# An adaLN transformer block on one core: second quad's weights staged in the prologue, Wo in two halves, norm pieces moved to the end of a step, bias products moved to ScalarE

**Profile.** The page is one execution under the profiler, slowest core; times in us unless marked ns, Lnnn a source line. Parts: engine busy times, 40 slices in busy tenths (PEclk is TensorE's granted clock), DMA queues, the critical chain, the costliest instruction groups (busy, mean ns, idle before and its releaser), DMA issues.

```text
span 923.1 us, 15910 instructions
## 1 busy us (share of the span) xinstructions
PE 779.6 (84%) x4808; PEld 462.7 (50%) x4808; DVE 667.8 (72%) x1235; ACT 565.7 (61%) x1280; POOL 555.3 (60%) x454
## 2 busy tenths in 40 slices
PE   7455876899978898899999796999998887998966
PEld 5123543566644553566654443666644544665522
DVE  4289696898978685789853785888835875896535
ACT  3263764777763676677752675777733784875336
POOL 1374666678862556888851647878834648886005
PEclk9877999899998999899999999999999999999988
DMA  5632241232320220322210112232211112221000
GB/s 206 193 98 64 58 114 35 71 91 58 70 69 1 47 47 12 92 59 66 56 42 23 36 35 64 55 69 58 59 24 34 36 24 77 61 63 30 1 1 23
DMA packets 31828, 53.51 MB, mean 58 GB/s; under 512 B 5248, under 2 KB 8320, under 8 KB 31744
## 3 DMA queue, kind: packets, MB, share of 16 engines
q1 hardware_dynamic: 31744, 52.48, 22.1%
HBM read 16.81 MB, written 2.10 MB: 20 GB/s over the span
## 4 chain that ended last, share of the span: by engine, by line
PE 47%; issue 19%; POOL 17%; DVE 8%; ACT 7%; DMA 1%; POOLq 0%; ACTq 0%; DVEq 0%; SPq 0%
PE q_bank L940 9%; PE t_bank L940 8%; PE k_bank L940 8%; PE ctx_bank L940 7%; POOL rotated L464 6%; PE s_bank L940 6%; PE t_bank L1000 5%; POOL rotated L467 4%; POOL q_split L481 2%; ACT arena L643 1%; ACT s_bank L571 1%; DVE pT_split L731 1%; PE t_bank L960 1%; DVE arena L697 1%; DVE prob L723 1%
## 5 line engine op out<-in xcount | busy, mean ns | idle before, releaser
L464 POOL TENSOR_TENSOR rotated<-swapped,cos_sin 128x512 f32<-128x512 f32 x128 | 164.8, 1288 | 21.2 <-DMA swapped<-biased 21.2
L467 POOL TENSOR_TENSOR rotated<-rotated,turned 128x512 f32<-128x512 f32 x128 | 169.6, 1325 | 10.0
L481 POOL TENSOR_TENSOR k_split<-rotated,k_split 128x512 f16<-128x512 f32 x64 | 73.9, 1155 | 144.0 <-ACT k_split L565 144.0
L1000 PE MATMUL t_bank<-ident,prob 128*128 128x128 f32 x640 | 102.0, 290 | 56.9 <-DVE pT_split L731 36.2
L552 ACT ACTIVATE pT_split<-t_bank 128x512 f16<-128x512 f32 (+1 forms) x192 | 93.7, 522 | 75.6 <-PE t_bank L1000 75.6
L731 DVE TENSOR_TENSOR pT_split<-t_bank,pT_split 128x512 f16<-128x512 f32 (+1 forms) x192 | 108.9, 594 | 37.2 <-ACT pT_split L552 34.9
L571 ACT ACTIVATE s_bank<-s_bank,neg_max 128x512 f32<-128x512 f32 (+3 forms) x256 | 128.5, 502 | 2.4 <-DVE neg_max L737 1.3
L940 PE MATMUL s_bank<-k_split,q_split 128*128 128x512 f16 (+3 forms) x768 | 129.2, 305 | 0.0
L723 DVE TENSOR_SCALAR prob<-s_bank,row_rcp 128x512 f32<-128x512 f32 (+3 forms) x256 | 123.3, 544 | 2.3
L1000 PEld LDWEIGHTS t_bank<-ident,prob 128*128 128x128 f32 x640 | 72.0, 146 | 94.8 <-DVE pT_split L731 40.1
L940 PE MATMUL ctx_bank<-pT_split,v_split 128*128 128x512 f16 (+3 forms) x768 | 118.5, 306 | 0.0
(11 more groups left out here) (126 smaller groups left out, 1205.3 us busy)
## 6 DMA issues: line engine op xcount, KB each, us to landing
swapped<-biased SPq DMA_DIRECT2D x256, 128.0 KB, 2.3
residual<-in_wqkvT SPq DMA_DIRECT2D x9, 512.0 KB, 5.3
x_in<-in_xT SPq DMA_DIRECT2D x4, 512.0 KB, 4.4
arena<-in_woT SPq DMA_DIRECT2D x1, 2048.0 KB, 12.8
residual<-in_xT SPq DMA_DIRECT2D x4, 512.0 KB, 5.0
out_T<-residual SPq DMA_DIRECT2D x8, 256.0 KB, 2.0
arena<-in_wqkvT SPq DMA_DIRECT2D x3, 512.0 KB, 7.5
residual<-in_wmod SPq DMA_DIRECT2D x1, 1024.0 KB, 10.1
```

Of the source, the lines that this page charges most:

```text
L464: nc.gpsimd.tensor_tensor(rotated[:, i], swapped[:, i], cos_sin[:, 1], ALU.mult).then_inc(rope_sin, 1)
L467: nc.gpsimd.tensor_tensor(rotated[:, i], rotated[:, i], turned[:, i], ALU.add).then_inc(rope_done, 1)
L481: nc.gpsimd.tensor_tensor(to[:, o, 1], rotated[:, i], to[:, o, 0], ALU.subtract).then_inc(low, 1)
L1000: last = nc.tensor.transpose(bank[:, o:o + P], prob[:, (j + 1) % 2, of:of + P], ident[:, :])
```

**Old kernel.**

- timed runs, median of 3 (lowest to highest): 925.77 us (925.24 to 930.0)
- profiled execution: its time, its span: 924.95 us, 923.1 us
- TensorE matmul busy: 779.6 us (84%)
- VectorE busy: 667.8 us (72%)
- ScalarE busy: 565.7 us (61%)
- GpSimd busy: 555.3 us (60%)
- mean granted TensorE clock: 0.949 of full

**Computes.**

```python
# x: 4 batches x 512 positions x 256 features, 16 heads of 128; f32
mod = (silu(c) @ wmod).reshape(4, 6, 1, 256)          # sa, ca, ga, sb, cb, gb
ga, gb = (2 * (g >= 0) - 1) * maximum(abs(g), 0.25)   # for each of the two
h = layernorm(x) * (1 + ca) + sa
q, k, v = heads(h @ Wq.T + bq), heads(h @ Wk.T + bk), heads(h @ Wv.T + bv)
q, k = rope(q), rope(k)                               # rotate halves, cos and sin
weights = softmax(causal(q @ k.T / sqrt(128)))
x = x + ga * (merge(weights @ v) @ Wo.T + bo)
h = layernorm(x) * (1 + cb) + sb
u = square(relu(h @ ternary(W_fc).T))                 # ternary: sign x scale in groups of 64
x = x + gb * (rms_norm(u) @ ternary(W_proj).T)
```

**Change tried.** Eight edits go together. The second quad's weights (1.5 MB) are queued in the prologue with no wait; the modulation weights get staging room of their own in tiles that are idle at that time. Wo (2 MB) is loaded as two halves, queued after the swaps of steps 0 and 1 of the first quad instead of whole before the first swap. The pieces of a layer norm stand at the end of a step on TensorE, ScalarE and VectorE instead of in its middle, and so do the weight splits of ScalarE. The low part of the values is taken before the splits on VectorE. The gates are formed in VectorE's prologue instead of in step 2. The effective bias and its products run on ScalarE instead of VectorE. The first quad starts when the Wq and Wk parts are split, and waits for Wv at its step 2.

```diff
-        wmod_sb = residual[...]
+        wmod_sb = [pT_split[...], prob[...]]
...
+            def load_wo(half):
+                if half == 0:
+                    sp.wait_ge(w_hi, 3)
+                    sp.wait_ge(w_lo, 3)
+                heads = slice(half * H // 2, (half + 1) * H // 2)
+                sp.dma_start(stage_wo[:, heads], woT[heads].rearrange("h p n -> p h n")).then_inc(wo_loaded[half], 16)
...
                     if runs(first, drain, j)[0]:
                         swap_halves(n, 0, q_swap, first and j == 0)
                         swap_halves(n, 1, k_swap, first and j == 0)
+                    if first and j < 2:
+                        load_wo(j)
...
             sp.dma_start(cos_sin[:, :, :], rope).then_inc(rope_loaded, 16)
+            load_w(1)
             load_x(1)
-            sp.wait_ge(mod_psum, 2)
-            load_w(1)
-            sp.wait_ge(w_hi, 3)
-            sp.wait_ge(w_lo, 3)
-            sp.dma_start(stage_wo, woT.rearrange("h p n -> p h n")).then_inc(wo_loaded, 16)
...
@@ ScalarE, quad
                         split_rotated(n, 0, q_split, o)
-                    if norm:
-                        norm_step(j, norm, uses)
-                    if splits_weights(g, j):
-                        split_w(g + 1, j)
                     for use in range(2 if normalise else 0):
                         turned_high(n, j, use, uses)
...
                         exponentials(n, j, 2)
+                    if splits_weights(g, j):
+                        split_w(g + 1, j)
                     if value:
                         ctx_high(n, h_lag + j)
+                    if norm:
+                        norm_step(j, norm, uses)
                     if first and j in WO_STEPS:
                         half = heads_half(j)
-                        act.wait_ge(wo_loaded, 16)
+                        act.wait_ge(wo_loaded[WO_STEPS.index(j)], 16)
...
+                if first:
+                    add_bias()
+
+            def add_bias():
+
+                act.wait_ge(ctx_free, 1)
+                act.wait_ge(gate_step, 10)
+                act.wait_ge(bias_loaded, 48)
+                for m in range(DC):
+                    nc.scalar.activation(bo_eff[:, m:m + 1], bo_sum[:, m:m + 1], ACT.Identity, bias=bias_o[:, m:m + 1],
+                                         scale=OUT_UNSCALE).then_inc(bo_step, 1)
+                act.wait_ge(bo_step, 2)
+                for m in range(DC):
+                    nc.scalar.activation(gate_bo[:, m], gate[:, 0, m], ACT.Copy, scale=bo_eff[:, m:m + 1]).then_inc(bo_step, 1)
+                act.wait_ge(bo_step, 4)
+                nc.scalar.activation(gate[:, 0], gate[:, 0], ACT.Copy, scale=OUT_UNSCALE).then_inc(gates_ready, 1)
...
@@ VectorE, quad
                     if low_pending(first, h_lag, j):
                         ctx_low(n - 4, h_lag + j - 1)
-                    if norm:
-                        norm_step(j, norm, uses)
                     if project:
                         times_cos(n, 0, q_swap, q_cos, h_lead + j, first and j == 0)
...
                         turned_low(n, j, 2, uses)
+                    if score:
+                        value_low(n, j, uses)
+                    if norm:
+                        norm_step(j, norm, uses)
                     if splits_weights(g, j):
                         split_w(g + 1, j)
-                    if first and j == 2:
-                        make_gates()
...
-                    if score:
-                        value_low(n, j, uses)
                 if first:
-                    add_bias()
+                    sum_bias()
...
             take_mod(GA, 4, 2)
+            make_gates()
...
@@ TensorE, quad
-                    pe.wait_ge(w_lo, 3 * (g + 1))
+                    pe.wait_ge(w_lo, 3 * (g + 1) - (g == 0))
...
-                    if norm:
-                        norm_step(j, norm, uses)
                     for use in range(2 if normalise else 0):
                         turn_probs(n, j, use, uses)
                     for bank in range(len(S_BANKS) if score else 0):
                         scores(n, j, first and j == 2, bank)
                     if normalise:
                         turn_probs(n, j, 2, uses)
+                    if first and j == PAIR:
+                        pe.wait_ge(w_lo, 3)
                     if score:
                         project_values(j, *value_pair(b, h_lead, h_lag, j), uses)
+                    if norm:
+                        norm_step(j, norm, uses)
```

More of the change, by code:

```diff
@@ L105, in adaln_block @@
         x_res, x_mid, y_out = (residual[:, k] for k in range(3))
-        wmod_sb = residual[:, :, :, :].rearrange("p k c n -> p (k c n)").rearrange("p (c n) -> p c n", c=DC)
+        wmod_sb = [pT_split[:, :, :, :].rearrange("p s t n -> p (s t n)").bitcast(F32)[:, 0:4 * D].rearrange("p (c n) -> p c n", c=DC),
+                   prob[:, :, :].rearrange("p s n -> p (s n)")[:, 0:8 * D].rearrange("p (c n) -> p c n", c=DC)]
         stage_w = [arena[:, 0:3072].rearrange("p (m c n) -> p m c n", m=3, c=DC)] + [residual] * (QUADS - 1)
@@ L163, in adaln_block @@
         wmod_loaded = [sem("wmod_loaded_a"), sem("wmod_loaded_b")]
-        w_loaded = [sem("wq_loaded"), sem("wk_loaded"), sem("wv_loaded")]
+        w_loaded = [[sem(name + parity) for name in ("wq_loaded", "wk_loaded", "wv_loaded")] for parity in ("_even", "_odd")]
         tern_loaded = [sem("tern_loaded0"), sem("tern_loaded1")]
-        wo_loaded, xres_loaded, out_stored = map(sem, ("wo_loaded", "xres_loaded", "out_stored"))
+        wo_loaded = [sem("wo_loaded0"), sem("wo_loaded1")]
+        xres_loaded, out_stored = map(sem, ("xres_loaded", "out_stored"))
         consts, w_hi, w_lo, wo_hi, wo_lo, bias_scaled, bias_split = map(
             sem, ("consts", "w_hi", "w_lo", "wo_hi", "wo_lo", "bias_scaled", "bias_split"))
-        c_exped, silu_step, mod_psum, mod_ready, gate_step, bo_psum, gates_ready = map(
-            sem, ("c_exped", "silu_step", "mod_psum", "mod_ready", "gate_step", "bo_psum", "gates_ready"))
+        c_exped, silu_step, mod_psum, mod_ready, gate_step, bo_psum, bo_step, gates_ready = map(
+            sem, ("c_exped", "silu_step", "mod_psum", "mod_ready", "gate_step", "bo_psum", "bo_step", "gates_ready"))
         tern_cast, tern_absed, tern_signs, tern_step, tern_signed, tern_product = map(
@@ L338, in load_w @@
                     sp.dma_start(stage_w[q][:, m], wqkvT[m, :, :, q * 512:(q + 1) * 512].rearrange("c p n -> p c n"))\
-                        .then_inc(w_loaded[m], 16)
+                        .then_inc(w_loaded[q % 2][m], 16)
+            def load_wo(half):
[4 more added lines that the diff above has]
+                sp.dma_start(stage_wo[:, heads], woT[heads].rearrange("h p n -> p h n")).then_inc(wo_loaded[half], 16)
             def load_wmod(first, kinds, part):
                 cols = slice(first * D, (first + kinds) * D)
-                sp.dma_start(wmod_sb[:, :, cols], wmod[:, :, cols].rearrange("c p n -> p c n"))\
+                sp.dma_start(wmod_sb[part], wmod[:, :, cols].rearrange("c p n -> p c n"))\
                     .then_inc(wmod_loaded[part], 16)
@@ L507, in split_w @@
             def split_w(q, m):
-                act.wait_ge(w_loaded[m], 16 * (q + 1))
+                act.wait_ge(w_loaded[q % 2][m], 16 * (q // 2 + 1))
                 nc.scalar.activation(w_split[:, 0, m, :, q * 512:(q + 1) * 512], stage_w[q][:, m], ACT.Copy,
@@ L809, in make_gates, with sum_bias @@
                         .then_inc(gate_step, 1)
-            def add_bias():
+            def sum_bias():
                 dve.wait_ge(bo_psum, 1)
@@ L815, in add_bias @@
                                         AX_X, ALU.add).then_inc(ctx_free, 1)
[L816 to L824, removed]
             def ternary_masks(k):
@@ L1061, in modulations @@
                     last = product(ctx_bank[:, k * B:(k + 1) * B],
-                                   [(wmod_sb[:, c, k * P:(k + 1) * P], c_silu[:, c]) for c in range(DC)])
+                                   [(wmod_sb[part - 1][:, c, (k - first * DC) * P:(k - first * DC + 1) * P], c_silu[:, c])
+                                    for c in range(DC)])
                 last.then_inc(mod_psum, 1)
```

**After the run.** The kernel now needs 3.8% less time.

The changed kernel takes 892.41 us (median; 890.21 to 893.0), the kernel before 926.08 us beside it. The ratio is 0.9624, with a 95% interval of 0.9592 to 0.9656: 3.8% faster, or about 35 us of 926 us (33.7 us between the two medians). That lies inside the stated range of 889 to 917 us, 12 us under the forecast of 904 us.

A forecast was written before the change was run, and what follows sets the result against it. In the first three quads, waits of one fixed-order program for another were taken as the bound, no engine for long. Swap 8 - 3, gates 5 and norm pieces 12 sum to 22 us less: 904 us, range 889 to 917 us.

The forecast's parts named there:

- the norm pieces, 12 us: First three quads: norm pieces last in the step remove about a quarter of GpSimd's 50.7 us wait for ScalarE, 12 us.
- about no change: Quads with a second norm: the feed-forward part behind the last norm piece loses what the steps gain, net about zero.
- the first swap, 8 us less and 3 us given back: First quad: first rotation near 30 us instead of 38.24, about 8 us less; Wo halves delaying later swaps give back 3.
- the gates, 5 us: First quad, 64.86 to 70.03 us: moving gate work to VectorE's prologue, which has room, saves 5 us.
- The other side: 24 norm steps: ScalarE waits for VectorE, some 1.5 us lost each; 14 us loss, near 940 us; slower by over 0.5%: 0.06.
- The forecast of 22 us: Total saving ahead of the later batches, 8 - 3 + 5 + 12 us, moving the end one for one.
- the bias products: Effective bias products: too few to count, so given no term in the sum.

**Why the prediction was right in direction, and where its sum was short.**

**The main cause.** The kernel became 3.8% faster (ratio 0.9624, about 35 us), and the main cause is that one piece of each layer norm no longer stands in the middle of a step. A layer norm is cut into four pieces, 0 to 3, one in each of four steps (a quad), and the costly one is piece 1. In it GpSimd sums the squares behind its rotation, TensorE averages them, VectorE adds epsilon and ScalarE takes the inverse root; each engine has one fixed program, so the heads waited behind that ring on four engines at once. With this piece alone moved to the end of its step (and the low part of the values of that step ahead of it on VectorE), and everything else as before, the kernel took 897.1 us against 928.0 us beside it (ratio 0.9672, about 30 us). With the piece in its old place and only GpSimd's sum taken out of the ring (TensorE averages both tiles of squares itself) it took 909.1 us against 926.2 us (ratio 0.9797). So the link from GpSimd is about 60% of it, by the intervals two fifths to over four fifths, and the rest fits the stop of ScalarE and VectorE in the middle of the step, which was not tried by itself. The other 5 us of the 35 are what the loads, the other pieces and the smaller moves add. They also shift where the gain stands: in the changed kernel 17.3 us of it are there when the first head's probabilities begin, where piece 1 alone gives 2.8 us.

**Right in size, wrong in how it spreads: the norm pieces, 12 us in the first three quads.** All four pieces moved alone brought 9.9 us in the traces up to the end of quad 2, and piece 1 moved alone 12.9 us. The estimate, a quarter of GpSimd's 50.7 us of waits for ScalarE, had that size by judgement and not by derivation, so that it came near is in part luck. The wait fell to 29.9 us with all of the change. The prediction spread the effect over all four pieces. That was wrong: moving all four alone took 905.5 us, 8 us more than moving piece 1 alone.

**Wrong, and the step that made the sum short: "about no change" in the quads with a second norm.** The argument was that the feed-forward part, right behind the last norm piece, would lose what the steps gain. It looked at piece 3, while the gain is at piece 1, two steps earlier. In the traces the changed kernel gained 9.0 us from quad 3 to the end of quad 15, in the three groups of quads with a second norm and nowhere else; with piece 1 alone it was 14.8 us. The feed-forward part did not take it back: from the last head of that quad to the second head behind it, with the feed-forward part between, it took 44.5 us before and after in the first batch, and 44.7 us in the second. Before the change, the step of piece 1 took 13.98, 12.95 and 12.97 us in the three batches from one head's probabilities to the next, and 9.78 us after it, while a quad without a norm takes 8.71 to 8.77 us a step. That excess of 4.2 to 5.2 us in each of three batches was in the trace of before and was not looked at, since TensorE was busy there for most of each slice.

**Right at the rotation, wrong in what it is worth: the first swap, 8 us less and 3 us given back.** With the swaps no longer behind 2 MB of Wo and nothing else changed, the first rotation came 7.3 us earlier (30.94 against 38.24 us). In the changed kernel it came 10.4 us earlier (27.84 us): the other 3.1 us are there at the first head's projection already, which starts at 21.32 us instead of 24.41 us. Of these, 1.1 us is a wait for the third weight split that the new start leaves out; in the rest TensorE's small products before it took 4.62 us instead of 6.54 us, and no run shows why. The third rotation, whose swap is queued behind the first half of Wo, started at 37.42 us with no wait, so nothing was given back to the halves. The Trainium skill, "DMA: Bandwidth & Descriptors", section "Queues, rings and completion order", states that each of the DMA engines consumes descriptors in ring order; the traces agree: Wo was queued at 24.78 us and took 12.8 us to land, the rotation behind it started at 38.24 us after a wait of 15.15 us, and with Wo behind the first swaps that wait was 7.75 us. But the loads alone are worth little: with them as the only change the kernel took 923.9 us against 928.0 us (ratio 0.9961, 1 to 6 us). The second swap had to wait for ScalarE, which stood in norm piece 0 for 3.64 us, and after that ScalarE stood in piece 1 for 8.61 us. More of the head start is kept where the ring has been taken away. In the traces the probabilities of the first head begin 3.6 us earlier by the loads alone, 2.8 us by piece 1 alone, and 15.2 us with both (and the gates, the bias and the start of the first quad moved). How much of that excess belongs to the pair and how much to the smaller moves was not separated.

**Wrong: the gates, 5 us.** The 5.2 us of gate work in step 2 (64.86 to 70.03 us) was mostly VectorE waiting inside short instructions while GpSimd ran: in the prologue the same work took 1.9 us. With the gates put back into step 2 of the changed kernel it took 892.0 us, as the changed kernel did (892.4 us). The trace with them put back leaves at most 2 us for them at the first scored head.

**The other side.** The way to a slower kernel was that ScalarE, stopping at the end of each norm step for VectorE, hands out the next head late. Something of the kind exists: all pieces moved alone lost 8 us against piece 1 moved alone. In the changed kernel it is too small to tell: with pieces 0, 2 and 3 put back it took 890.0 us, ratio 0.96 (0.9548 to 0.9651), against 0.9624 (0.9592 to 0.9656) with them at the end. The net of the change was a gain and not the loss of 14 us.

**The sum.** By the traces the changed kernel is ahead by 17.3 us when the first head's probabilities begin; it gains 10.1 us more in quads 1 and 2 and 9.0 us in the later groups, and loses 1.7 us in the last, partial quad. That loss is in one step, at a granted clock of 0.88 where the kernel before had 1.00, and a step of the third group (30.08 against 28.50 us, clock 0.94 against 1.00) holds another 1.6 us of that kind. The forecast of 22 us had 10 us for the first, 12 us for the second and nothing for the third. What the bias products and the earlier start of the first quad without Wv did was not tried by itself. Nor was the changed kernel tried with piece 1 alone put back.

**What to carry to other kernels.**

Where every engine has one fixed order, look for a small chain that visits several engines and stands in the middle of a repeated step. Find the piece whose first operand is made last, and move that piece to where its operand has long been ready; then check whether the other pieces need to move at all (here 897.1 us with one piece moved and 905.5 us with all four). Compare the length of a step that carries such a piece with one that does not: here 13.0 to 14.0 us against 8.8 us showed the place in the trace of before, though the engine looked busy in the slices. The change took 3.2 to 4.2 us off each such step. A load taken from in front of a short transfer pays only if the consumer is not stopped by the next wait.

**What the runs showed of the hardware that was not expected.**

VectorE and GpSimd hold each other up until an instruction of the other has ended. In the changed kernel:

```profile
20.86 1.22 DVE L700 SCALAR_TENSOR_TENSOR w_split<-arena,w_split 128x1024 f16<-128x1024 f32 x1 [0.19 <-ACT w_split L516]
21.23 1.98 POOL L460 TENSOR_TENSOR arena<-x_in 128x512 f32<-128x512 f32 x1 [18.70 <-DMA x_in<-in_xT]
...
29.20 1.27 POOL L474 TENSOR_TENSOR rotated<-rotated,turned 128x512 f32<-128x512 f32 x1
29.22 2.33 DVE L700 SCALAR_TENSOR_TENSOR w_split<-residual,w_split 128x1024 f16<-128x1024 f32 x1
...
30.43 2.25 POOL L471 TENSOR_TENSOR rotated<-swapped,cos_sin 128x512 f32<-128x512 f32 x1
```

A weight split of this shape takes 1.22 us when it starts ahead of a GpSimd instruction, and that one then takes 1.98 us instead of 1.26 us. It takes 2.33 us when it starts just behind one (29.22 us), which is about that instruction's remaining 1.25 us and its own 1.22 us; and then the next rotation takes 2.25 us instead of 1.27 us. The Trainium skill, "SBUF — State Buffer", section "Who interferes with whom", states that a VectorE instruction with two SBUF inputs contends with a GpSimd instruction that reads SBUF, and that the lock is exclusive; these rows agree, as the splits read both inputs from SBUF. The gates of the kernel before show such a stretch too:

```profile
63.81 2.25 POOL L464 TENSOR_TENSOR rotated<-swapped,cos_sin 128x512 f32<-128x512 f32 x1
64.86 1.23 DVE L797 TENSOR_SCALAR gate_sign<-mod 128x8 f32<-128x8 f32 x1
...
66.08 0.16 DVE L797 TENSOR_SCALAR gate_sign<-mod 128x8 f32<-128x8 f32 x1
```

The same instruction on 128x8 took 1.23 us while GpSimd ran, ending with GpSimd's at 66.1 us, and 0.16 us right after it.

The isolated slips go with the clock. In single traces one step was 1.6 to 2.1 us longer than the same step of another kernel. One such step of the version with the gates back, in quad 11, and the same step of the changed kernel (the number behind GpSimd's busy time is the granted clock):

```profile
581.10:591.96 10.86, 10.74 (x65) 6.60 (x66) 7.92 (x16) 6.44 (x17) 5.51 (x5) 0.84 0.22 51
```

```profile
572.20:580.90 8.70, 8.61 (x63) 5.68 (x62) 7.82 (x17) 6.46 (x17) 5.47 (x5) 1.00 0.27 64
```

TensorE does about the same matmuls and is busy for 10.74 us instead of 8.61 us, while the other engines' busy time is as before. The other slips carry the same mark: quad 3 with the gates back (0.84), quad 11 with GpSimd's sum left out (0.84), quad 14 (0.94) and the last quad (0.88) of the changed kernel, each against 1.00 in the shorter step. Why the clock falls there in one trace and not in another stays open. A trace alone cannot decide a question of 2 us, and the granted clock of a stretch is the first thing to compare.
